# Experts' normed rows turned through DRAM and VectorE's block transposes, and copies reordered in cross-attention

**Trace summary.** How to read it: one execution, slowest core, us unless ns; L and a number is a source line. 1 busy time by engine, 2 the same in 40 slices (tenths; PEclk the granted TensorE clock), 3 DMA queues, 4 the chain that set the end, 5 groups by cost and what they waited for, 6 DMA issues and landing times.

```text
span 1271.8 us, 31121 instructions
## 1 busy us (share of the span) xinstructions
PE 1227.1 (96%) x11916; PEld 981.7 (77%) x11916; DVE 973.5 (77%) x1957; ACT 633.6 (50%) x1814; POOL 401.7 (32%) x477
## 2 busy tenths in 40 slices
PE   9999999999999999999999999999999999999998
PEld 8988677777777777777877778777788876778886
DVE  6649778888786777988888888888887885755563
ACT  4446433443333654546545465455555644555552
POOL 3213444454532111212132121321212231555353
PEclk9999999999999999999999999999999999999999
DMA  8542144444323354747547475575656015554620
GB/s 266 173 140 67 61 159 144 160 157 138 113 88 116 125 118 104 211 111 209 142 138 198 119 206 141 144 189 126 171 144 196 18 60 183 200 169 155 205 84 23
DMA packets 213681, 180.37 MB, mean 142 GB/s; under 512 B 128089, under 2 KB 164977, under 8 KB 213538
## 3 DMA queue, kind: packets, MB, share of 16 engines
q1 hardware_dynamic: 205218, 154.81, 42.4%
q0 software_dynamic: 8320, 23.62, 5.3%
HBM read 111.50 MB, written 70.39 MB: 143 GB/s over the span
## 4 chain that ended last, share of the span: by engine, by line
PE 67%; DVE 18%; DMA 6%; ACT 5%; issue 3%; SPq 1%; POOL 0%; DVEq 0%; POOLq 0%; ACTq 0%
PE bank L71 17%; PE bank L73 15%; PE bank L72 15%; PE bank L2446 4%; PE bank L2474 3%; DVE b_prob L1936 2%; DVE b_neg_top L1925 2%; PE bank L2430 2%; DMA main_probs<-b_prob 2%; PE bank L1306 2%; ACT b_prob L1704 2%; DVE b_pt L1945 2%; PE bank L1276 1%; PE bank L2461 1%; DMA raw<-in_L_xattn_Wkv_dram 1%
## 5 line engine op out<-in xcount | busy, mean ns | idle before, releaser
L1704 ACT ACTIVATE b_prob<-bank,b_neg_top 128x155 f32<-128x155 f32 x496 | 187.7, 414 | 160.3 <-DVE b_neg_top L1925 160.3
L71 PE MATMUL bank<-turned_h,big_h 128*128 128x512 f32 x320 | 130.0, 406 | 3.5 <-ACT wide L1711 2.0
L73 PE MATMUL bank<-turned_h,big_l 128*128 128x512 f32 x320 | 125.3, 392 | 0.0
L72 PE MATMUL bank<-turned_l,big_h 128*128 128x512 f32 x320 | 124.8, 390 | 0.0
L1925 DVE TENSOR_REDUCE b_neg_top<-bank 128x6 f32<-128x930 f32 (+1 forms) x93 | 91.9, 1012 | 33.1 <-PE bank L2446 33.0
L71 PE MATMUL bank<-b_wo_h,b_ot_h 128*128 128x512 f32 x256 | 109.0, 426 | 7.9 <-DVE b_ot_l L1963 5.7
L1704 ACT ACTIVATION_READ_ACCUMULATOR b_prob<-bank,b_neg_top 128x1 f32 x496 | 107.0, 216 | 0.0
L73 PE MATMUL bank<-b_wo_h,b_ot_l 128*128 128x512 f32 x256 | 101.3, 396 | 0.0
L1936 DVE TENSOR_TENSOR b_prob<-b_prob,b_recip 128x930 f32<-128x930 f32 (+1 forms) x93 | 98.1, 1055 | 3.2
L72 PE MATMUL bank<-b_wo_l,b_ot_h 128*128 128x512 f32 x256 | 100.5, 392 | 0.0
L1639 POOL TENSOR_TENSOR b_y_rstd<-b_var,minus_half 128x1 f32<-128x1 f32 x32 | 21.5, 670 | 209.2 <-DVE b_var L1915 209.1
(11 more groups left out here) (362 smaller groups left out, 3293.1 us busy)
## 6 DMA issues: line engine op xcount, KB each, us to landing
b_pt<-main_probs SPq DMA_DIRECT2D x108, 160.0 KB, 3.7
wide<-in_L_ffn_W_dram SPq DMA_DIRECT2D x16, 1024.0 KB, 5.6
main_probs<-b_prob SPq DMA_DIRECT2D x54, 256.0 KB, 2.5
b_pt<-main_probs SPq DMA_DIRECT2D x108, 96.0 KB, 2.4
main_probs<-b_prob SPq DMA_DIRECT2D x27, 384.0 KB, 3.1
slot_rows<-empty_row SPq DMA_DIRECT2D x8, 1032.0 KB, 5.6
a_xr<-in_x_dram SPq DMA_DIRECT2D x32, 256.0 KB, 2.9
x_scratch<-a_xr SPq DMA_DIRECT2D x32, 256.0 KB, 2.4
```

The costliest lines, as they stand in the source:

```text
L71: pe.matmul(out, lh, rh, start=first, stop=False)
L72: pe.matmul(out, lh, rl, start=False, stop=False)
L73: return pe.matmul(out, ll, rh, start=False, stop=last)
L1704: last = act.activation(prob[:, n % 2, j, h:h + 2 * L2 - 1:2], burst_banks(n, b)[:, h, o:o + L2], ACT.Exp, bias=neg_top[:, n % 2, h, j:j + 1],
```

**Starting point.**

- median of 3 runs: 1268.16 us (1268.15 to 1268.73)
- profiled execution's own time: 1273.5 us
- its span: 1271.8 us
- TensorE (matmul) busy: 1227.1 us, 96%
- VectorE busy: 973.5 us, 77%
- ScalarE busy: 633.6 us, 50%
- chain that ended last: PE 67%, DVE 18%, DMA 6%, ACT 5%, issue 3%
- mean granted TensorE clock: 0.996 of full
- one expert, from the last ReLU of one to that of the next: 24.4 us (1133.97, 1158.39, 1182.61, 1207.03)

**Task.**

```python
def _L0_ffn_ref(inputs, Wr, br, W1, b1, W2, b2):
    ...
    logits = x @ Wr + br
    probs = jax.nn.softmax(logits, axis=-1)
    gate = jnp.max(probs, axis=-1, keepdims=True)
    idx = jnp.argmax(probs, axis=-1)
    ...
    expert_in = jnp.einsum('nd,nec->ecd', x, dispatch)
    h = jax.nn.relu(jnp.einsum('ecd,edf->ecf', expert_in, W1) + b1[:, None, :])
    eo = jnp.einsum('ecf,efd->ecd', h, W2) + b2[:, None, :]
    out = jnp.einsum('ecd,nec->nd', eo, combine)
    return out.reshape(B, T, D)
x = x + _L0_attn_ref(_layernorm(x, axis=-1), ...)
x = x + _L0_xattn_ref(_layernorm(x, axis=-1), ctx_2048, ...)
x = x + _L0_ffn_ref(_layernorm(x, axis=-1), ...)
```

**Modification.** From expert 2 on, TensorE no longer turns the rows. VectorE norms the next expert's rows at the start of an expert's work, SyncE stores them (1 MB) in DRAM, and four loads bring them back with 128-column blocks and 32-row blocks exchanged, in runs of 512 bytes. VectorE then transposes 32x32 blocks within each row tile, two tiles ahead of the first result and two behind it. ScalarE and VectorE make the high and low parts from that buffer in SBUF. The contraction's order changes with this, so W1's rows are loaded in the same order, by four loads in place of one. The next expert's rows are issued behind the four loads.

In cross-attention, ScalarE and VectorE take copies of the turned rows earlier in the first step of a group, the halves of the attention's output come ahead of other work in the later steps, and one turn of probabilities moves behind a query product.

```diff
--- before.py
+++ after.py
@@ -1854,16 +1854,15 @@
                 route_exp(i - 1)
             if turning:
                 xt_copy(i + 1, 0)
+                xt_copy(i + 1, 1)
             if tiled(n + 1):
                 expo(n + 1, 0)
-            if crossing(n):
+            if turning:
+                xt_copy(i + 1, 2)
+            if crossing(n) and not (t == 1 and i):
                 pt_copy(n, 0)
-            if turning:
-                xt_copy(i + 1, 1)
             if tiled(n):
                 pt_copy(n, 2)
-            if turning:
-                xt_copy(i + 1, 2)
             if tiled(n):
                 pt_copy(n, 3)
             if turning:
@@ -1874,6 +1873,7 @@
                 expo(n + 1, 1)
             if t == 1 and i and querying:
                 q_copy(i + 1, 1)
+                pt_copy(n, 0)
             if not deferred(i, t) and not turning and tiled(n - 1):
                 w_copy(n - 1)
             if tiled(n - 2):
@@ -1888,13 +1888,18 @@
                 q_copy(i + 1, 2 * t)
             if quartered(n - 2):
                 keep_parts(n - 2)
-            if tiled(n + 1):
+            early = t > 0 and n > 1
+            if tiled(n + 1) and not early:
                 expo(n + 1, 2)
             if tiled(n):
                 ot_copy(n, 0)
+                if early:
+                    ot_copy(n, 1)
+            if tiled(n + 1) and early:
+                expo(n + 1, 2)
             if deferred(i, t) and tiled(n - 1):
                 w_copy(n - 1)
-            if tiled(n):
+            if tiled(n) and not early:
                 ot_copy(n, 1)
             if turning:
                 q_copy(i + 1, 0)
@@ -2325,12 +2332,12 @@
                 route_gates(i - 1)
             if t == 3 and there(i - 1):
                 route_slots(i - 1)
-            if tiled(n + 1):
+            if turning:
+                add_residual(n - 2)
+                xt_copy(i + 1, 2)
+            if tiled(n + 1) and not turning:
                 scale(n + 1, 0)
-            if turning:
-                xt_copy(i + 1, 1)
-                xt_copy(i + 1, 2)
-            if (t == 0 or t == 1 and i or n in (2, NT - 1)) and tiled(n - 2):
+            if (t == 1 and i or n in (2, NT - 1)) and tiled(n - 2):
                 add_residual(n - 2)
             if n == 2:
                 x_stats(0, 1)
@@ -2343,6 +2350,7 @@
                 x_norm(0, 1)
             if turning:
                 xt_copy(i + 1, 3)
+                scale(n + 1, 0)
                 cross(n, 1)
                 need(dve, s["x2_made"], n - 1)
                 norm_stats("y", n - 1, row(n - 2), EPS1)
@@ -2376,6 +2384,9 @@
                 add_residual(n - 1)
             if t and there(i + 2):
                 x_norm(i, t)
+            if crossing(n) and t > 0:
+                ot_copy(n, 0)
+                ot_copy(n, 1)
             if tiled(n + 1):
                 scale(n + 1, 2)
             if n == NT - 1:
@@ -2386,16 +2397,13 @@
                 ot_copy(n, 0)
                 ot_copy(n, 1)
                 return
-            if tiled(n):
+            if t == 0:
                 ot_copy(n, 0)
-            if not deferred(i, t) and tiled(n):
                 ot_copy(n, 1)
             if t == 2 and there(i - 1):
                 read_counts(i - 1)
             if tiled(n - 2):
                 logits(n - 2)
-            if deferred(i, t) and tiled(n):
-                ot_copy(n, 1)
             if deferred(i, t) and tiled(n - 1) and i < NG - 2 or turning:
                 w_stats(n - 1)
             if t == 1 and there(i - 1):
@@ -2665,6 +2673,7 @@
                     output(n - 1, 6, 8)
             if asked and t == 1 and i:
                 queries(i + 1, 1)
+                turn_p(n, 0)
             if now:
                 turn_p(n, 4)
             if shown:
@@ -2775,7 +2784,7 @@
 
     names = ("w_loaded0 w_loaded1 w_high w_low b_loaded0 b_loaded1 rows_loaded0 rows_loaded1 "
              "normed scaled based tails x_turned x_high x_low h_done h_relu h_high h_low "
-             "o_done res_made scattered0 scattered1 scattered2 scattered3").split()
+             "o_done res_made scattered0 scattered1 scattered2 scattered3 y_stored y_moved y_blocked").split()
     s = {n: sem("c_" + n) for n in names}
 
 
@@ -2796,6 +2805,12 @@
 
         return (e - par) // 2 if isinstance(e, int) else (e - par) >> 1
 
+    y_dram = nc.dram_tensor("normed_rows", (G, P, D), F32, kind="Internal").ap()
+
+    def carried(e):
+
+        return not isinstance(e, int) or e > 1
+
     def opens(e):
 
         return isinstance(e, int) and e == 0
@@ -2803,6 +2818,14 @@
     def rows_there(eng, e, par):
 
         hold(eng, s[f"rows_loaded{par}"], 16 * (times(e, par) + par))
+
+    def blocks(k):
+
+        return y[:, k, :].rearrange("p (a c t) -> p c a t", a=4, c=KD)
+
+    def across(a, k):
+
+        return a[:, :, k * P:(k + 1) * P].rearrange("p c (a t) -> p c a t", a=4)
 
     @block.sync
     def _(sp):
@@ -2820,11 +2843,15 @@
                 need(sp, s["tails"], e - 1)
                 sp.dma_start(rows[:, par, :, :], slot_tiles[:, bass.ds(G * e, G), :])\
                     .then_inc(s[f"rows_loaded{par}"], 16)
-                for m, w in enumerate((w1, w2)):
-                    need(sp, s["w_low"], 2 * (e - 2) + m + 1)
-                    sp.dma_start(raw[:, m, :].rearrange("p (k n) -> p k n", k=KD),
-                                 w[bass.ds(e, 1), :, :].rearrange("a (k p) n -> p (a k) n", p=P))\
-                        .then_inc(s[f"w_loaded{m}"], 16)
+                need(sp, s["w_low"], 2 * (e - 2) + 1)
+                for b in range(4):
+                    sp.dma_start(raw[32 * b:32 * b + 32, 0, :].rearrange("p (k n) -> p k n", k=KD),
+                                 w1[bass.ds(e, 1), P * b:P * (b + 1), :].rearrange("a (k p) n -> p (a k) n", k=KD))\
+                        .then_inc(s["w_loaded0"], 16)
+                need(sp, s["w_low"], 2 * (e - 2) + 2)
+                sp.dma_start(raw[:, 1, :].rearrange("p (k n) -> p k n", k=KD),
+                             w2[bass.ds(e, 1), :, :].rearrange("a (k p) n -> p (a k) n", p=P))\
+                    .then_inc(s["w_loaded1"], 16)
             need(sp, s["h_relu"], KD * (e - 1))
             need(sp, s["scaled"], G * (e - 1))
             with nc.allow_non_contiguous_dma(reason="a bias by column"):
@@ -2833,6 +2860,15 @@
             sp.dma_start(b2_b[:, par, :], b2[bass.ds(e, 1), :].to_broadcast([P, D]))\
                 .then_inc(s[f"b_loaded{par}"], 16)
 
+        def carry(e):
+
+            sp.wait_ge(s["normed"], G * e)
+            sp.dma_start(y_dram.rearrange("k p d -> p k d"), y[:, :, :]).then_inc(s["y_stored"], 16)
+            sp.wait_ge(s["y_stored"], 16 * (e - 1))
+            for b in range(4):
+                sp.dma_start(y[32 * b:32 * b + 32, :, :].rearrange("j k (a i) -> j (k a) i", a=4),
+                             y_dram.rearrange("k (a j) (b i) -> b j (k a) i", a=4, b=4)[b]).then_inc(s["y_moved"], 16)
+
         def first_load(e, par):
 
             sp.wait_ge(late["w_done"], late["outputs"])
@@ -2846,6 +2882,8 @@
         def work(e, par, more):
             if more:
                 load(e + 1, 1 - par)
+                if carried(e + 1):
+                    carry(e + 1)
         run(sp, first_load, work)
 
     @block.gpsimd
@@ -2876,7 +2914,7 @@
     @block.scalar
     def _(act):
         def weights(e, par, m):
-            need(act, s[f"w_loaded{m}"], 16 * e)
+            need(act, s[f"w_loaded{m}"], 64 * e - 48 if m == 0 else 16 * e)
             act.activation(w_h[par][:, m, :, :], raw[:, m, :].rearrange("p (k n) -> p k n", k=KD), ACT.Copy)\
                 .then_inc(s["w_high"], 1)
 
@@ -2894,7 +2932,12 @@
                     .then_inc(s["scaled"], 1)
 
         def xt_copy(e, k):
-            need(act, s["x_turned"], G * (e - 1) + k + 1)
+            if carried(e):
+                act.wait_ge(s["h_done"], KD * e)
+                act.wait_ge(s["y_blocked"], G * (e - 2) + k + 1)
+                act.activation(across(xt_h, k), blocks(k), ACT.Copy).then_inc(s["x_high"], 1)
+                return
+            need(act, s["x_turned"], k + 1)
             act.activation(xt_h[:, :, k * P:(k + 1) * P],
                            x_bank[k % 2][:, :].rearrange("p (k t) -> p k t", k=KD), ACT.Copy)\
                 .then_inc(s["x_high"], 1)
@@ -2933,7 +2976,8 @@
     @block.vector
     def _(dve):
         def norm(e, par):
-            need(dve, s["x_turned"], G * (e - 1))
+            if carried(e):
+                dve.wait_ge(s["x_low"], G * (e - 1))
             rows_there(dve, e, par)
             for k in range(G):
                 dve.tensor_scalar(y[:, k, :], rows[:, par, k, 0:D], rows[:, par, k, D + 3:D + 4],
@@ -2952,8 +2996,19 @@
             dve.tensor_scalar(token[:, par, :], rows[:, par, :, D + 1].bitcast(I32), 0, None, ALU.add)\
                 .then_inc(s["tails"], 1)
 
+        def turn_blocks(e, half):
+
+            if half == 0:
```

(20 more changed lines are left out.)

**Forecast.** TensorE was taken to bound the kernel in the experts. A loss of 7 us in five experts, 4 us more for expert 2 and about 5 us saved in cross-attention gave +6 us: 1274 us, range 1254 to 1288.

**After the run.** Run time went up by 3.4%.

The kernel took 1312.34 us (median of 4 runs, 1311.69 to 1312.86) against 1268.16 us before: ratio 1.0341, 95% interval 1.032 to 1.0362. The change costs 44 us. The profiled execution after took 1311.69 us with a span of 1310.0 us. The two profiles lie only 38.2 us apart, as the execution profiled before ran 5 us over its median.

The account below looks back on a forecast made before the run.

Parts of the forecast that it names:

- Its store: Experts: store issued near 1177 behind a weight and a bias load, 8.4 us to land, ending near 1185.
- the time at which TensorE wants the third output tile: Experts: TensorE, without transposes, would want it near 1188.5 and stall about 3.1 us for the first result.
- the loads' time: Experts: four loads behind the store, landing near 1189.5, from smaller ones of this kind that take 3.7 us.
- the faster case: Store and loads land 2 or 3 us sooner, about 8 us of transposes saved: 1255 us; faster by over 0.2%: chance 0.38.
- A saving of 5 us: Cross-attention: earlier copies save about 5 us of TensorE's 7.6 us waiting for turns and 5.7 us for low halves.
- The prediction had 1.4: Net loss in us in each of five experts, from a stall of about 3.1 us without the transposes; 7 us together.
- a later bias load: Expert 2: its bias load lands later still than in the other experts, adding 4 us.
- the prediction had 11: All six experts: 7 us lost over five of them and 4 us added for expert 2.

**Why the prediction was wrong.**

**The cause.** The change takes sixteen transposes from TensorE in each of six experts and has VectorE wait for a round trip of the rows through DRAM in front of the first result of the expert that runs. That trip is too long: TensorE, out of free output banks, stands 5.6 us in each expert (8.3 us in the first of them) and then runs slowly. With the store and the four loads left out, and everything else of the change kept, the kernel took 1269.55 us instead of 1312.34. The rest is cross-attention: its reordered copies alone, with the experts as before, took 1274.59 us against 1268.13.

**Right in kind.** The prediction named this mechanism in the experts: the store queues behind a weight and a bias load, the loads come behind it, VectorE's fixed order holds the result back, and TensorE stalls longer than the transposes took. Its store was right: about 10 us from the end of VectorE's weights to landing, measured 10.0 us (1163.47 to 1173.44). So was the time at which TensorE wants the third output tile: 13.7 us behind the same point, measured 13.8 (1177.28).

**First step that failed: the loads' time.** The prediction took a landing 4.5 us behind the first issue, from cross-attention's smaller loads of the same kind, which land in 3.7 us. Measured: 7.4 us (1173.44 to 1180.87). Hence a gap of 5.6 us and not 3.1. Each load fills only 32 partitions; from 1175.5 to 1180.5 us they moved 196 GB/s, where the same bytes in the same 512-byte runs, spread over all 128 partitions by each load, moved 307 GB/s and let VectorE start 5.6 us behind the first issue. So the narrow loads account for 1.8 of the 2.9 us that were missing, and 1.1 us stays open. W1, cut into four such loads as well, landed 9.3 us behind its issue, there behind the load of the rows. The small loads of cross-attention hardly show this rate: 160 KB are 0.8 us of their 3.7 at 196 GB/s and 0.5 at 307, by estimate from these two rates.

The Trainium skill, page "SBUF — State Buffer", section "Door 1: The DMA port swizzle (why `[64,N]` ≈ `[32,N]`)", states that a DMA's bandwidth depends on how many of 16 ports its partitions reach, that partitions 0 to 31 reach 8 of them, and gives 189 GB/s for these and 328 GB/s for all 128, at 1 MiB. The trace agrees over these stretches, with 196 and 307 GB/s, but not at the very start of the narrow loads, with 313 GB/s from 1175.0 to 1175.5.

**Second: the clock was left out.** Behind the gap eleven matmuls started 0.43 us apart instead of 0.235, with the granted clock at 0.50, that is 1.2 GHz: 2.3 us an expert that the prediction didn't have. With 22 unused matmuls in the gap the clock stayed up and each later expert was 2.3 us shorter; the kernel took 1305.73 us. The gap is the cause of the low clock, and the clock's part, 2.3 us beside a gap of 5.6, is the smaller one.

**Third: the faster case had less to win.** Behind the stall the 1.75 us of transposes came whole, as the sum below shows. But the prediction's case for a faster kernel, with the rows there in time, counted on about 8 us of them. With no round trip at all an expert took 23.5 to 23.8 us instead of 24.2 to 24.4: about 0.7 us came, and over the kernel 5.0 us (1269.55 against the 1274.59 with the reordered copies alone). TensorE then waits for VectorE's result and for its last low part, two gaps of some 0.4 us beyond the normal start-to-start.

**Fourth: cross-attention went the other way.** A saving of 5 us was forecast, from waits for turns of rows (7.6 us) and for low halves (5.7 us). The first went and the second fell to 3.8 us, but ScalarE, which now takes the halves of the attention's output ahead of four exponentials, stands 4.1 us for them and comes late to its copy of the output product. TensorE now waits 14.3 us for that copy where it waited 2.0. Net +6 us in the times. The forecast subtracted waits without asking what the earlier copies delay on the engine that makes them.

**The sum.** Per expert 5.6 (gap) + 2.3 (slow matmuls) − 1.75 (transposes) = 6.1 us, the measured 24.4 to 30.5. The prediction had 1.4. For expert 2 it added 4 us for a later bias load; that expert lost 6.6 us (26.0 to 32.5), and what TensorE waited for was the trip and not the biases: VectorE's norming took 3.2 us where it takes 2.1 later, the store 8.1 us and the loads 7.6 us. Six experts make some 37 us, where the prediction had 11, and cross-attention 6, where it had a gain of 5: together 43 of 44 us.

**What else moves the loss.** With VectorE's transposes placed behind the second result, the kernel took 1290.19 us: a later place hides part of the trip, but the next expert's products then wait for it. With the store issued ahead of W2's load it landed in 4.2 us instead of 7.9, and the kernel took 1286.55 us. Neither alone reaches the time of before; the two were not tried together.

**What to carry to other kernels.**

A detour that takes work from the limiting engine is judged by its latency from the last input to the first use, in the program order of the engine that waits, and not by what it takes from the busy time: here 1.75 us an expert were taken out and a chain of 19 us put in, with work for only about 14. Size each DMA of such a chain in its place in the queue and by how many partitions it fills. To a stall of some microseconds on TensorE add the slow matmuls behind it, and to a copy moved ahead the work that it pushes back.

**What was new about the hardware.**

- Four loads into 32 partitions each moved 196 GB/s from 1175.5 us on, after 313 GB/s in the half microsecond before; four loads of the same bytes and run length over 128 partitions moved 307 GB/s.
- In a gap of 5.6 us TensorE's granted clock fell to 0.50, and it was there from 1181.0 to 1187.4 us; with 22 matmuls in the gap it stayed at 1.00.
- A 1 MB store to DRAM landed 4.2 us after its issue with the queue free, and 7.9 us behind 1.3 MB of loads issued just before it.
